# A recommendation tower: one-hot lookups of small tables over all four batch tiles instead of three

**Trace summary.** One profiled execution on the slowest core, in us unless ns is written; L12 is line 12 of the kernel. 1 busy time (PEld: TensorE's weight loads), 2 busy tenths in 40 slices (PEclk: granted clock), 3 DMA queues, 4 the chain that ended last, 5 costly groups with the idle time before them and its releaser, 6 DMA issues.

```text
span 126.0 us, 3581 instructions
## 1 busy us (share of the span) xinstructions
PE 100.5 (80%) x1551; PEld 93.4 (74%) x1551; DVE 52.2 (41%) x123; ACT 63.8 (51%) x108; POOL 75.4 (60%) x78
## 2 busy tenths in 40 slices
PE   4999296867298809989899899659997789839992
PEld 4999195856296609878889799549996789739991
DVE  3199776792959995009990000041000330050000
ACT  3097564899756941395989634005521264102232
POOL 2387878787888877778887878777777710000000
PEclk9999977999959995899999999995999999985999
DMA  2899999999999761221111212121212210000000
GB/s 56 283 284 269 296 260 330 338 243 279 263 243 238 185 185 42 70 55 55 42 46 43 62 42 68 42 68 47 62 48 61 57 31 5 5 0 0 5 0 1
DMA packets 7021, 14.83 MB, mean 118 GB/s; under 512 B 2959, under 2 KB 3727, under 8 KB 6878
## 3 DMA queue, kind: packets, MB, share of 16 engines
q1 hardware_dynamic: 4580, 9.44, 28.2%
q0 software_dynamic: 2272, 4.66, 13.5%
q10 hardware_dynamic: 154, 0.51, 1.2%
HBM read 14.60 MB, written 0.00 MB: 116 GB/s over the span
## 4 chain that ended last, share of the span: by engine, by line
PE 47%; POOL 23%; issue 13%; DMA 8%; ACT 5%; DVE 2%; ACTq 0%
POOL rows L279 23%; PE shared_ps L433 10%; PE gram_ps L465 10%; PE mlp_ps L516 7%; PE mlp_ps L505 6%; PE mlp_ps L493 5%; DMA rows<-tbl,ids_sb 5%; PE turned_ps L448 4%; DMA ids_sb<-ids 3%; PE mlp_ps L525 1%; PE shared_ps L479 1%; ACT xT L377 1%; PE turned_ps L505 1%; DVE gT L322 1%; DVE zc L329 1%
## 5 line engine op out<-in xcount | busy, mean ns | idle before, releaser
L279 POOL DMA_INDIRECT rows<-tbl,ids_sb x71 | 74.6, 1051 | 25.1 <-issue 21.0
L322 DVE STREAM_TRANSPOSE gT<-gram_ps 128x864 f32<-128x864 f32 x4 | 4.3, 1082 | 47.4 <-PE gram_ps L465 47.4
L309 DVE TENSOR_SCALAR hot<-idb,rowid 125x384 fp32r<-125x384 int32 x66 | 22.6, 412 | 0.0
L433 PE MATMUL shared_ps<-hot,high 125*128 125x384 f32 x88 | 21.1, 389 | 0.8 <-ACT xT L371 0.7
L448 PE MATMUL turned_ps<-ident,rows 128*128 128x128 f32 x71 | 12.0, 297 | 9.9 <-DMA rows<-tbl,ids_sb 9.8
L377 ACT COPY xT<-turned_ps 128x512 f32<-128x512 f32 (+1 forms) x19 | 12.3, 659 | 13.6 <-PE turned_ps L448 13.4
L433 PE MATMUL shared_ps<-hot,low 125*128 125x384 f32 x88 | 18.8, 358 | 0.0
L433 PEld LDWEIGHTS shared_ps<-hot,high 125*128 125x128 f32 x88 | 17.4, 217 | 1.4 <-issue 1.2
L448 PEld LDWEIGHTS turned_ps<-ident,rows 128*128 128x128 f32 x71 | 8.7, 151 | 12.3 <-DMA rows<-tbl,ids_sb 11.7
L433 PEld LDWEIGHTS shared_ps<-hot,low 125*128 125x128 f32 x88 | 17.5, 212 | 0.0
L371 ACT COPY xT<-shared_ps 128x384 f32<-128x384 f32 x11 | 10.2, 923 | 11.7 <-PE shared_ps L433 11.7
(11 more groups left out here) (32 smaller groups left out, 66.9 us busy)
## 6 DMA issues: line engine op xcount, KB each, us to landing
raw<-tbl SPq DMA_DIRECT2D x10, 448.0 KB
idb<-ids_small SPq DMA_DIRECT2D x3, 576.0 KB, 9.5
rows<-tbl,ids_sb POOLq DMA_INDIRECT x71, 5.3
w_sb<-W_top SPq DMA_DIRECT2D x1, 1024.0 KB, 9.5
raw<-tbl SPq DMA_DIRECT2D x10, 52.0 KB
w_sb<-W_top SPq DMA_DIRECT2D x1, 512.0 KB, 11.0
raw<-tbl ACTq DMA_DIRECT2D x1, 448.0 KB
idb<-ids_small SPq DMA_DIRECT2D x2, 192.0 KB, 6.9
```

The lines of the kernel that those rows point to most:

```text
L279: pool.indirect_dma_start(out=rows[:, t % 2, slot, :], out_offset=None, in_=tables[i], in_offset=bass.IndirectOffsetOnAxis(ap=ids_sb[:, t, ...
L309: last = nc.vector.tensor_scalar(hot[:, j % PART_BUFFERS, c, :], idb[0:SMALL_P, j, :], rowid[0:SMALL_P, c:c + 1], None, ALU.is_equal)
L433: last = nc.tensor.matmul(look_ps, part[:, j % PART_BUFFERS, c * DIM:(c + 1) * DIM], hot[:, j % PART_BUFFERS, c, :], start=part is high an ...
```

**Timings so far.**

| what | before |
|---|---|
| time, median of three (lowest to highest) | 131.57 us (127.91 to 132.17) |
| span of the profiled execution | 126.0 us |
| TensorE busy | 100.5 us (80%) |
| VectorE busy | 52.2 us (41%) |
| ScalarE busy | 63.8 us (51%) |
| GpSimd busy | 75.4 us (60%) |
| DMA queue share of 16 engines, 10 to 40 us | 1.04 |
| DMA queue share, 60 to 100 us | 0.16 to 0.20 |
| mean granted TensorE clock | 0.932 of full speed |

**Reference program.**

```python
e = jnp.stack([tbl_0[ids[:, 0]], ..., tbl_25[ids[:, 25]]], axis=1)       # 512 x 26 x 128
combined = jnp.concatenate([dense[:, None, :], e], axis=1)               # 512 x 27 x 128
z = jnp.einsum('bfd,bgd->bfg', combined, combined)[:, IU0, IU1]          # 351 pairs of each row
h = jnp.concatenate([dense, z, dense], axis=1)                           # 512 x 607
h = jnp.maximum(h @ W_top1 + b_top1, 0.0)                                # 512 x 512
h = jnp.maximum(h @ W_top2 + b_top2, 0.0)                                # 512 x 256
y = h @ W_top3                                                           # 512 x 1
```

**Patch.** The lookups cover all four tiles (512 columns), so tile 0 gathers only the fifteen large tables. The ids of the small tables are 16-bit instead of 32-bit. The eleven small tables come in one array padded to 1024 rows, with one load each. The high part is ScalarE's cast of the raw table itself, and the low part is VectorE's difference of the raw table and the high part, in two halves; the separate cut on VectorE is gone. VectorE makes seven of the eight one-hot chunks. Lookups alternate between two PSUM banks that the layers use later, and the pairs have their own bank. The last lookup is done in two pieces (tiles 0 and 1, then tiles 2 and 3). Each gram is two steps, placed between other steps. The warm-up has 30 transposes instead of 56, and the weights are loaded behind table 8 instead of table 4. The order of steps on all three engines is new.

```diff
-SMALL_P = SMALL // CHUNKS
-SMALL_16 = SMALL_P // 16 * 16
+SMALL_P = 128
 ONEHOT = [2, 4, 5, 8, 13, 14, 16, 18, 22, 23, 25]
 GATHERED = [i for i in range(TABLES) if i not in ONEHOT]
-LOOKED_UP = BATCH - TILE
-ID_PIECES = [range(0, 1)] + [range(k, min(k + 3, len(ONEHOT))) for k in range(1, len(ONEHOT), 3)]
+ID_PIECES = [range(0, 1), range(1, 2), range(2, 4), range(4, 7), range(7, len(ONEHOT))]
 RAW_BUFFERS = 3
-CUT_BUFFERS = 2
 PART_BUFFERS = 3
-WARM_UP = 56
-DVE_CHUNKS = 6
+WARM_UP = 30
+DVE_CHUNKS = 7
+HALF = CHUNKS // 2
...
 TENSOR_STEPS = steps("""
-look 0, turn 0 0, look 1, turn 0 1, look 2, turn 0 2, look 3, turn 0 3, look 4, turn 0 4, look 5, turn 0 5,
-turn 0 6, look 6, gram 0, look 7, turn 1 0, look 8, dense 0 0, dense 0 1, turn 1 1, pairs 0, turn 1 2,
-turn 1 3, look 9, layer1 0, turn 2 0, look 10, layer2 0, gram 1, layer3 0, turn 2 1, turn 2 2, dense 1 0,
-dense 1 1, pairs 1, turn 2 3, layer1 1, layer2 1, gram 2, turn 3 0, dense 2 0, dense 2 1, turn 3 1, layer3 1,
-pairs 2, turn 3 2, turn 3 3, layer1 2, gram 3, layer2 2, dense 3 2, dense 3 3, pairs 3, layer3 2, dense 3 1,
-dense 3 0, layer1 3, layer2 3, layer3 3""")
+look 0 0 4, look 1 0 4, turn 0 0, look 2 0 4, turn 0 1, look 3 0 4, turn 0 2, look 4 0 4, turn 0 3, look 5 0 4,
+look 6 0 4, turn 1 0, look 7 0 4, turn 1 1, look 8 0 4, turn 1 2, look 9 0 4, look 10 0 2, turn 1 3, gram 0 0,
+look 10 2 4, gram 0 1, turn 2 0, gram 1 0, pairs 0, dense 0 0, dense 0 1, layer1 0, gram 1 1,
+layer2 0, turn 2 1, dense 1 0, dense 1 1, pairs 1, layer3 0, layer1 1, turn 2 2, layer2 1, turn 2 3, gram 2 0,
+layer3 1, dense 2 0, dense 2 1, gram 2 1, turn 3 0, turn 3 1, turn 3 2, pairs 2, layer1 2, turn 3 3, gram 3 0,
+gram 3 1, layer2 2, dense 3 0, dense 3 1, dense 3 2, dense 3 3, pairs 3, layer3 2, layer1 3, layer2 3,
+layer3 3""")
 VECTOR_STEPS = steps("""
-split 0, hot 0, hot 1, split 1, split 2, hot 2, split 3, split 4, hot 3, hot 4, split 5, hot 5, split 6,
-hot 6, split 7, hot 7, split 8, hot 8, pack 0, split 9, hot 9, split 10, hot 10, pack 1, pack 2, pack 3""")
+hot 0, low 0, hot 1, low 1, hot 2, low 2, hot 3, low 3, hot 4, low 4, hot 5, low 5, hot 6, low 6, hot 7, low 7,
+hot 8, low 8, hot 9, low 9, hot 10, low 10, pack 0, pack 1, pack 2, pack 3""")
 SCALAR_STEPS = steps("""
-high 0, hot 0, hot 1, high 1, look 0, turn 0 0, hot 2, look 1, high 2, turn 0 1, high 3, hot 3, look 2,
-turn 0 2, high 4, hot 4, look 3, hot 5, turn 0 3, high 5, look 4, hot 6, turn 0 4, high 6, look 5, turn 0 5,
-high 7, turn 0 6, look 6, hot 7, high 8, hot 8, look 7, hot 9, high 9, turn 1 0, look 8, turn 1 1, pairs 0,
-high 10, hot 10, turn 1 2, turn 1 3, look 9, layer1 0, turn 2 0, look 10, layer2 0, layer3 0, turn 2 1,
-turn 2 2, pairs 1, turn 2 3, layer1 1, layer2 1, turn 3 0, turn 3 1, layer3 1, pairs 2, turn 3 2, turn 3 3,
-layer1 2, layer2 2, pairs 3, layer3 2, layer1 3, layer2 3, layer3 3""")
-def done_before(step, kind):
-    return sum(1 for s in TENSOR_STEPS[:TENSOR_STEPS.index(step)] if s[0] == kind)
-def dlrm(nc, dense, ids, ids_small, tables, w1, b1, w2, b2, w3, out):
-    fp32, fp32r, i32 = mybir.dt.float32, mybir.dt.float32r, mybir.dt.int32
+high 0, hot 0, high 1, hot 1, high 2, look 0, hot 2, high 3, look 1, turn 0 0, hot 3, high 4, look 2, turn 0 1,
+hot 4, high 5, look 3, turn 0 2, hot 5, high 6, look 4, turn 0 3, hot 6, high 7, look 5, hot 7, high 8, look 6,
+turn 1 0, hot 8, high 9, look 7, turn 1 1, hot 9, high 10, look 8, turn 1 2, hot 10, look 9, look 10,
+turn 1 3, look 11, turn 2 0, pairs 0, layer1 0, layer2 0, turn 2 1, pairs 1, layer3 0, layer1 1, turn 2 2,
+layer2 1, turn 2 3, layer3 1, turn 3 0, turn 3 1, turn 3 2, pairs 2, layer1 2, turn 3 3, layer2 2, pairs 3,
+layer3 2, layer1 3, layer2 3, layer3 3""")
+LOOKS = [s[1:] for s in TENSOR_STEPS if s[0] == "look"]
+def looks_through(j):
+    return max(n for n, look in enumerate(LOOKS) if look[0] == j) + 1
...
-        idb = sb("idb", [128, NO, LOOKED_UP], i32)
+        idb = sb("idb", [128, NO, BATCH], i16)
...
-        shared_ps = pb("shared_ps", [128, 512])
-        look_ps = shared_ps[:, 0:LOOKED_UP]
-        pairs_ps = shared_ps[0:KROWS, 0:NKT * TILE].rearrange("p (k b) -> p k b", k=NKT)
+        pairs_bank = pb("pairs_bank", [128, 512])
+        pairs_ps = pairs_bank[0:KROWS, 0:NKT * TILE].rearrange("p (k b) -> p k b", k=NKT)
         h2_ps = [mlp2_ps[:, 0:TILE], mlp_ps[:, 0, 2 * TILE:3 * TILE]]
         y_ps = mlp2_ps[:, TILE:TILE + 1]
+        def look_ps(n):
+            return mlp_ps[:, n % 2, 0:(LOOKS[n][2] - LOOKS[n][1]) * TILE]
...
-            table = tables[ONEHOT[k]].rearrange("(p c) d -> p (c d)", c=CHUNKS)
-            queue.dma_start(raw[0:SMALL_16, k % RAW_BUFFERS, :], table[0:SMALL_16]).then_inc(s_tbl[k % RAW_BUFFERS], 16)
-            queue.dma_start(raw[SMALL_16:SMALL_P, k % RAW_BUFFERS, :], table[SMALL_16:SMALL_P]).then_inc(s_tbl[k % RAW_BUFFERS], 16)
+            queue.dma_start(raw[:, k % RAW_BUFFERS, :], small[k].rearrange("(p c) d -> p (c d)", c=CHUNKS)).then_inc(
+                s_tbl[k % RAW_BUFFERS], 16)
         block = ctx.enter_context(nc.Block())
 
         @block.sync
         def _(sp):
             sp.dma_start(ids_sb[:], ids.rearrange("(p t) f -> p t f", t=TILES)).then_inc(s_ids, 16)
             load_small_ids(sp, 0)
+            load_table(sp, 1)
             load_small_ids(sp, 1)
-            load_table(sp, 1)
+            load_table(sp, 2)
+            load_small_ids(sp, 2)
             sp.dma_start(dense_sb[:], dense.rearrange("(p t) d -> p t d", t=TILES)).then_inc(s_dense, 16)
-            for k in range(2, NO):
-                if k in [piece.start - 1 for piece in ID_PIECES]:
-                    load_small_ids(sp, piece_of(k + 1))
-                if k >= RAW_BUFFERS:
-                    sp.wait_ge(s_low, k - RAW_BUFFERS + 1)
+            load_small_ids(sp, 3)
+            for k in range(RAW_BUFFERS, NO):
+                sp.wait_ge(s_low, 2 * (k - RAW_BUFFERS + 1))
                 load_table(sp, k)
-                if k == 4:
+                if k == 5:
+                    load_small_ids(sp, 4)
+                if k == 8:
...
-            def split(k):
-                dve.wait_ge(s_tbl[k % RAW_BUFFERS], 32 * (k // RAW_BUFFERS + 1))
-                if k >= CUT_BUFFERS:
-                    dve.wait_ge(s_high, k - CUT_BUFFERS + 1)
+            def low_part(k):
+                dve.wait_ge(s_high, k + 1)
                 if k >= PART_BUFFERS:
 
-                    dve.wait_ge(s_look, k - PART_BUFFERS + 1)
-                nc.vector.tensor_scalar(cut[:, k % CUT_BUFFERS, :].bitcast(i32), raw[:, k % RAW_BUFFERS, :].bitcast(i32), -4096, None,
-                                        ALU.bitwise_and).then_inc(s_cut, 1)
-                dve.wait_ge(s_cut, k + 1)
-                nc.vector.tensor_sub(low[:, k % PART_BUFFERS, :], raw[:, k % RAW_BUFFERS, :], cut[:, k % CUT_BUFFERS, :]).then_inc(s_low, 1)
+                    dve.wait_ge(s_look, looks_through(k - PART_BUFFERS))
+                for h in range(2):
+                    c = slice(h * HALF * DIM, (h + 1) * HALF * DIM)
+                    nc.vector.tensor_sub(low[:, k % PART_BUFFERS, c], raw[:, k % RAW_BUFFERS, c],
+                                         high[:, k % PART_BUFFERS, c].bitcast(fp32)).then_inc(s_low, 1)
 
             def one_hot(j):
 
@@ -303,12 +274,13 @@
                     dve.wait_ge(s_rowid, 1)
                 if j >= PART_BUFFERS:
 
-                    dve.wait_ge(s_look, j - PART_BUFFERS + 1)
+                    dve.wait_ge(s_look, looks_through(j - PART_BUFFERS))
                 dve.wait_ge(s_idb[piece_of(j)], 16)
                 for c in range(DVE_CHUNKS):
-                    last = nc.vector.tensor_scalar(hot[:, j % PART_BUFFERS, c, :], idb[0:SMALL_P, j, :],
-                                                   rowid[0:SMALL_P, c:c + 1], None, ALU.is_equal)
-                last.then_inc(s_hot, 1)
+                    last = nc.vector.tensor_scalar(hot[:, j % PART_BUFFERS, c, :], idb[:, j, :],
+                                                   rowid[:, c:c + 1], None, ALU.is_equal)
+                    if c in (HALF - 1, DVE_CHUNKS - 1):
+                        last.then_inc(s_hot, 1)
...
             def high_part(k):
 
-                act.wait_ge(s_cut, k + 1)
+                act.wait_ge(s_tbl[k % RAW_BUFFERS], 16 * (k // RAW_BUFFERS + 1))
                 if k >= PART_BUFFERS:
 
-                    act.wait_ge(s_look, k - PART_BUFFERS + 1)
-                nc.scalar.copy(high[:, k % PART_BUFFERS, :], cut[:, k % CUT_BUFFERS, :]).then_inc(s_high, 1)
+                    act.wait_ge(s_look, looks_through(k - PART_BUFFERS))
+                nc.scalar.copy(high[:, k % PART_BUFFERS, :], raw[:, k % RAW_BUFFERS, :]).then_inc(s_high, 1)
...
                 for c in range(DVE_CHUNKS, CHUNKS):
-                    last = nc.scalar.activation(apart[:, c - DVE_CHUNKS, :], idb[0:SMALL_P, j, :], ACT.Abs,
-                                                bias=rowid[0:SMALL_P, c:c + 1], scale=-1.0)
```

(127 more changed lines are left out.)

**Estimate beforehand.** VectorE's pace over the small tables was to bound the lookups, ending near 59 us; 59 + 47.4 + 8 - 3 gave 111 to 112 against 124 in the chain, 12.5 less, so 119 us from 131.57, range 113 to 127.

**Outcome.** Change in run time: +2.7%.

The changed kernel takes 131.52 us (median of five, 129.82 to 134.32); the kernel before, in as many runs, 127.91 us (126.86 to 132.17). The ratio is 1.027, with a 95% interval of 1.016 to 1.038: the change makes the kernel slower by about 3% (by the interval, 1.6 to 3.8%), against a forecast of 10% faster. The profiled execution took 130.8 us for a span of 129.1 us.

A forecast was written before the change was run, and what follows sets the result against it.

The forecast's parts named there:

- The step that failed: Small-table gathers of tile 0: dropping eleven was to take about 14 us of GpSimd and 0.7 MB away.
- VectorE's pace alone: First half: VectorE done near 54 to 55 us, the last lookup ending near 59 with waits for tables.
- the forecast's 59: Predicted end of the last lookup, near 59 us, 17.6 us earlier than the 76.6 of the kernel before.
- the longer lookups hide under VectorE's pace: TensorE's lookups: each 2.80 us grows by up to a third, 0.9 us, hidden under VectorE's pace.
- VectorE's own cost: Per small table: seven compares of 0.41 make 2.9 us, differences some 1.3; 4.2 us, 46 us for eleven.
- The strongest other side: 16-bit compares take 0.6 us, lookups end near 75, time 135 us; slower by over 2% was given 0.06.
- 47.4 + 8 - 3: After the last lookup: old chain 47.4 us, plus about 8 of work moved behind, less 3 of ScalarE queue waits.
- the forecast moved about 8: TensorE work between 52.3 and 76.6 us other than four lookups, half a gram and tile 1's transposes moves behind: about 8 us.
- The credit of 3 us: Waits on ScalarE's queue between 52.3 and 76.6 us of the kernel before, some 3 us, should go.
- The level from which the forecast was taken: Median time of the kernel before, 131.57 us, from which the predicted saving was subtracted.
- the same saving: Over the whole chain: 111 to 112 us against 124, 12.5 us less.

**Why the prediction was wrong.**

The main cause of the outcome: VectorE's stream of 512-column compares and differences, one behind the other without a gap, holds up GpSimd's gather instructions, and TensorE, whose steps are in a fixed order, stands for the rows of tile 0 while lookups that need none wait behind. In the changed kernel a gather that meets that stream takes 1.2 to 4.1 us instead of 0.94; TensorE waits 2.8 us at 24.8 us and 6.9 us at 33.5 us, in all as long as in the kernel before, so that the 4.7 us more of TensorE's own work that the change brings come out as a loss. With eight compares of 384 columns in place of seven of 512 from table 3 on (a quarter of each such one-hot chunk not made anew), VectorE as busy as in the changed kernel, and loads and matrix products the same, the kernel took 120.9 us against 131.5, and the waits for rows fell from 9.7 to 2.0 us. That run was timed once; the kernel before took 131.1 us beside it, and 125.8 to 132.5 over 19 executions in another series.

Point by point:

- The step that failed took eleven gathers fewer as about 14 us off GpSimd, and put no price on the gathers that stay: VectorE's pace alone was to set the lookups, with the last ending near 59 us. GpSimd's busy time fell by only 1.6 us over the whole gather group, and the last lookup ended at 69.2. In the run with compares of 384 columns they ended at 59.3, 9.9 us earlier: 7.7 of these are waits for rows that are gone (2.0 against 9.7 us), and 2.1 are TensorE's busy time up to there (54.6 against 56.7 us for the same products), since behind the wait of 6.9 us its granted clock was 0.51 from 40.4 to 44.7 us and a lookup's eight products with the high part took 3.68 us instead of 1.98.
- Nor does VectorE set the pace where the gathers are quick. In that same run VectorE was done with the last table at 49.8 us and TensorE waited 0.6 us in all for its compares, yet the last lookup ended at 59.3: TensorE's own work was the limit. That 59.3 meets the forecast's 59 is in part luck.
- That the longer lookups hide under VectorE's pace did not hold. They brought 8.5 us more of TensorE work (48.4 against 39.9 us), TensorE as a whole is busy 105.2 us against 100.5, and with the waits for rows as long as before (9.7 and 9.8 us) there was little to set against it: 4.7 us more work in a span 3.1 us longer.
- VectorE's own cost was sized well. A compare was put at 0.41 us from the line through 384 and 1024 columns and measured 0.41; a table was put at 4.2 us and, where VectorE runs freely, takes 3.97 (from 22.58 to 26.55).
- The strongest other side, that 16-bit ids would slow the compare itself to 0.6 us, did not happen: 0.41 with 16-bit ids. Nor do the ids explain the gathers: in the kernel before, 16-bit ids alone left the longest gather at 1.65 us (1.66 with 32-bit ids), and in the changed kernel 32-bit ids kept one of 4.07. Compares over 125 partitions as before kept four of 3.67 to 4.07.
- What follows the last lookup was put at 47.4 + 8 - 3, or 52.4 us to the last product (54.4 to the span's end), and measured 59.9 to the span's end: 5.5 more. Behind the last lookup TensorE is busy for 48.5 us against 39.8 before, 8.7 more, where the forecast moved about 8, and idles for 11.4 against 9.6. The credit of 3 us for waits on ScalarE's queue did not come, and could not: in the stretch from which it was taken, 52.3 to 76.6 us of the kernel before, TensorE was idle for 1.6 us in all. New waits came instead (0.66 us each in the chain for copies of transposed rows at 71.8 and 108.6, right ahead of a gram), and from the end of gram 2 to the end the changed kernel needs 28.8 us where the one before took 26.3. The run with compares of 384 columns has the same 59.9 us behind its last lookup, so this part is apart from the gathers.
- The level from which the forecast was taken was high: a median of 131.57 from three runs, with 7.6 us between the chain's end and the time. The records of the changed kernel show a time 1.7 us over the span (130.8 and 129.1), and further series of the kernel before have medians of 127.9 us (five executions) and 129.2 (nineteen), and 131.1 in a single one. From 127.9 the same saving would have read 115 to 116.

The Trainium skill, in SBUF — State Buffer, section "SBUF: two separate sides", says that VectorE in a two-port mode locks GpSimd out of a shared port pair for the whole instruction, so that GpSimd cannot write the descriptors of the DMAs that it issues. The trace agrees as to who is held up and by whom: 0.94 us per gather with VectorE idle, up to 4.07 beside the compares of 512 columns, while the table loads of the other queues ran denser in the run that left out five of VectorE's seven compares per table, in which the gathers recovered (319 against 225 GB/s from 20 to 30 us). But with compares of 384 columns, just as unbroken, the gathers took 0.94 to 1.02 us: here the measurement decides, and being shut out for one instruction at a time costs next to nothing. That the long gathers miss their turn between one instruction and the next, again and again, fits their steps of 0.4 us, but it is inferred and not shown.

What stays open: why gathers take 1.02 us beside compares of 384 columns and 1.28 or more beside those of 512, and at which length that turns; no length in between was run. The gathers of 3.67 us and more all began during the two differences, and in the run with 384 columns, once those compares had begun, no gather began in the first 1.1 us of them; so it is not shown whether the width of the compares ends the longest gathers directly or by moving the moment at which each gather begins. And the 32-bit ids made the changed kernel some 4% faster relative to the kernel before (0.987 against 1.027) with a gather of 4.07 us still there in the profiled execution, which was 2.6 us slower than the median; no run tells why.

**What to carry to other kernels.**

When a change makes VectorE's stream denser or its instructions longer, look at what GpSimd issues in the same stretch: a gather issued there is work of GpSimd beside its transfer, and its length under load has to be read from a stretch with instructions of the new length, not from the mean before. An engine that is well off the limit by busy share (GpSimd 57%) can still set the end, by being late for one step of a fixed order. Its wait has a second price here, the lower clock behind it. Moving that step back in the order only shifts the wait to the next consumer; the gathers themselves must get through, and shorter instructions on VectorE did that here.

**What the runs showed of the hardware that was not expected.**

- Gather instructions beside compares of 512 columns mostly last 1.28, 1.69, 2.09, 3.67 or 4.07 us. Steps of about 0.4 us recur among them, which is the distance of two compares (2.85/7, or 0.41 us); the longest end 0.1 us behind a whole series of seven, and in every kernel began 0.1 or 0.5 us into the differences ahead of it. Those that begin inside a series mostly take 1.28.
- With compares of 384 columns, about 0.33 us apart (the first of a series begins at 22.42, the second at 22.75), gathers took 0.94 to 1.02 us although VectorE had no idle time from 20 to 50 us. A compare a quarter narrower doubled the rate of gathers: ten begun against five in 14 us.
- Differences of 1024 columns hold gathers up as well. In the kernel before all eight gathers of 1.55 to 1.66 us overlap one, as the gather of 20.24 to 21.89 us does with the difference that ends at 21.08; those beside compares of 384 columns alone took 1.02.
- A compare reading 16-bit ids costs VectorE the same as one reading 32-bit ids (median 408 and 411 ns at 384 columns).
